# Attention's projections in a four-layer kernel: unstaged value inputs, stores per batch, buffers filled as words, an earlier mask

**Trace summary.** The page is one execution under the profiler, slowest core; times in us unless marked ns, Lnnn a source line. Parts: engine busy times, 40 slices in busy tenths (PEclk is TensorE's granted clock), DMA queues, the critical chain, the costliest instruction groups (busy, mean ns, idle before and its releaser), DMA issues. The chain is left out here.

```text
span 1711.5 us, 25423 instructions
## 1 busy us (share of the span) xinstructions
PE 1339.5 (78%) x7305; PEld 718.4 (42%) x7305; DVE 1244.6 (73%) x2366; ACT 873.4 (51%) x1616; POOL 919.8 (54%) x746
## 2 busy tenths in 40 slices
PE   6838888888788889989354899998998998704627
PEld 2313333333333389889332344443443343303524
DVE  6999999999997552252676988899889886352305
ACT  5746666666665635565232266655655566402310
POOL 1479899998995056334653021123643553775740
PEclk9878999999989979999777899999999999857859
DMA  1029000000000046777324212112211204032325
GB/s 55 0 81 341 20 0 0 0 0 0 0 0 0 0 127 184 215 205 215 101 77 139 60 38 52 31 32 59 63 46 40 64 12 100 11 56 75 92 92 183
DMA packets 124811, 122.66 MB, mean 72 GB/s; under 512 B 30099, under 2 KB 103040, under 8 KB 122297
## 3 DMA queue, kind: packets, MB, share of 16 engines
q1 hardware_dynamic: 102796, 97.47, 20.5%
q0 software_dynamic: 10240, 15.79, 3.2%
q10 hardware_dynamic: 11660, 8.01, 1.6%
HBM read 76.68 MB, written 50.52 MB: 74 GB/s over the span
## 5 line engine op out<-in xcount | busy, mean ns | idle before, releaser
L1964 ACT ACTIVATE t_PT<-t_ps_s 128x1024 f32<-128x1024 f32 (+3 forms) x384 | 294.1, 811 | 230.6 <-PE t_ps_s L2275 229.5
L1989 DVE TENSOR_REDUCE t_negm<-t_ps 128x1 f32<-128x512 f32 (+4 forms) x624 | 368.3, 640 | 52.1 <-PE t_ps L2256 29.8
L464 POOL TENSOR_TENSOR s_HC<-s_H,X 128x1024 f32<-128x1024 f32 x128 | 307.1, 2418 | 39.3 <-DVE s_H L585 29.2
L629 PE MATMUL ps_y<-s_HC,ident 128*128 128x512 f32 x512 | 265.9, 644 | 21.0 <-POOL s_HC L464 19.6
L2256 PE MATMUL t_ps<-heads 128*128 128x512 bf16 (+3 forms) x768 | 233.6, 341 | 41.6 <-DVE t_negm L1989 21.6
L1896 POOL TENSOR_SCALAR_AFFINE_SELECT t_PT<-t_PT 128x512 f32<-128x512 f32 x128 | 84.5, 660 | 310.5 <-ACT t_PT L1964 310.2
L2275 PE MATMUL t_ps_s<-heads 128*128 128x512 bf16 (+3 forms) x768 | 179.4, 327 | 3.8 <-ACT t_PT L1964 2.1
L2290 PE MATMUL t_ps_c<-t_PT,t_VG 128*32 128x512 f32 (+3 forms) x1536 | 163.9, 500 | 1.1 <-ACT t_CT L1926 0.6
L2256 PEld LDWEIGHTS t_ps<-heads 128*128 128x128 bf16 x768 | 73.5, 99 | 204.7 <-DVE t_negm L1989 142.7
L525 ACT ACTIVATE s_dA<-m_DT,s_A 128x512 f32 (+1 forms) x192 | 127.5, 712 | 59.5 <-DVE s_H L585 58.6
L629 PEld LDWEIGHTS ps_y<-s_HC,ident 128*128 128x128 f32 x512 | 95.9, 200 | 123.6 <-issue 67.6
(11 more groups left out here) (326 smaller groups left out, 2343.8 us busy)
## 6 DMA issues: line engine op xcount, KB each, us to landing
f_w<-in_W_dram SPq DMA_DIRECT2D x93, 256.0 KB, 5.2
y_Y<-token_expert_rows SPq DMA_DIRECT2D x8, 1024.0 KB, 11.2
token_expert_rows<-X SPq DMA_DIRECT2D x42, 192.0 KB, 2.6
heads<-q_parts SPq DMA_DIRECT2D x42, 192.0 KB
heads<-k_parts SPq DMA_DIRECT2D x14, 576.0 KB
expert_rows<-X SPq DMA_DIRECT2D x27, 192.0 KB, 2.4
f_XS<-expert_rows SPq DMA_DIRECT2D x19, 256.0 KB
expert_rows_out<-f_YB ACTq DMA_DIRECT2D x19, 256.0 KB
```

The lines of the kernel that those rows point to most:

```text
L464: nc.gpsimd.tensor_tensor(HC[:, g % RING], H[:, g % RING], row_wide(C_sb[:, g % RING, :], 2), ALU.mult).then_inc(s_hc, 2)
L629: nc.tensor.matmul(ps_y[c][:], ident[:], HC[:, g % RING, c, :], start=g == 0, stop=g == N - 1, skip_group_check=True).then_inc(s_y, 1)
L1964: nc.scalar.activation(PT[:, n % RP, 2 * p:2 * p + 2, 0:wd], src, ACT.Exp, scale=DK ** -0.5).then_inc(s_exp, 1)
L1989: nc.vector.tensor_reduce(out, ps_1[use % BANKS1][:, 0:h * width].rearrange("p (h k) -> p h k", h=h), AX.X, ALU.max, negate=True).then_inc ...
```

**Old kernel.**

| what | before |
| --- | --- |
| median of 3 runs | 1711.15 us |
| profiled execution, its time | 1713.43 us |
| profiled execution, its span | 1711.5 us |
| busy: PE, DVE, POOL, ACT | 1339.5, 1244.6, 919.8, 873.4 us |
| projection stage: first matmul | 879.20 us |
| projection stage: last instruction of VectorE begins | 910.05 us |
| attention stage: first instruction of GpSimd | 919.66 us |
| attention stage: first matmul | 922.51 us |

**Reference program.**

```python
q = jnp.einsum('bsd,hdk->bhsk', embeddings, Wq) + bq[None, :, None, :]
k = jnp.einsum('bsd,hdk->bhsk', embeddings, Wk) + bk[None, :, None, :]
v = jnp.einsum('bsd,hdk->bhsk', embeddings, Wv) + bv[None, :, None, :]
scores = jnp.einsum('bhqk,bhsk->bhqs', q, k) / jnp.sqrt(jnp.float32(dk))
causal_mask = jnp.triu(jnp.ones((s, s), dtype=bool), k=1)
scores = jnp.where(causal_mask, jnp.float32(-1000000000.0), scores)
weights = jax.nn.softmax(scores, axis=-1)
ctx = jnp.einsum('bhqs,bhsk->bhqk', weights, v)
concat = ctx.transpose(0, 2, 1, 3).reshape(b, s, d)
return concat @ Wo + bo
```

**Modification.**

- Values are computed from `X2` itself, with no copy into `stage` by GpSimd, and TensorE's loop over the chunks is unrolled.
- `parts` holds two sequences instead of four chunks, in as many bytes. A store moves one part of one operand of a whole sequence: 24 stores of 256 KB instead of 48 of 128 KB, issued after the second chunk of the sequence. The stores' rows in DRAM are 2 KB instead of 1 KB. Chunks 4 and 6 wait for the stores of sequences 0 and 1.
- The K buffers are filled through a 4-byte view, with a word that holds two bf16 ones. Both fills of a head group follow each other at once.
- The f32 mask, its bf16 copy and the bf16 identity are made at the start of the projection stage instead of the start of the attention stage.

```diff
-        stage = sb("stage", [P, 2, CH])
-        parts = sb("parts", [P, RQ, 2, PARTS, CH], BF16)
+        parts = sb("parts", [P, 2, 2, PARTS, SEQ], BF16)
+        own = lambda i, x, a: parts[:, i // 2 % 2, x, a, i % 2 * CH:(i % 2 + 1) * CH]
...
-            for i in range(NCH):
+            for b in range(BATCH):
                 for x in range(2):
-                    sp.wait_ge(s_p2, i * 2 + x + 1)
+                    sp.wait_ge(s_p2, (2 * b + 1) * 2 + x + 1)
                     for a in range(PARTS):
-                        cols = slice(i % 2 * CH, (i % 2 + 1) * CH)
-                        rows = dram["k"][i // 2, a, :, :, cols] if x else dram["q"][i // 2, :, a, :, cols]
-                        sp.dma_start(rows.rearrange("d h t -> h d t"), parts[:, i % RQ, x, a, :]).then_inc(s_d[i % RQ], 16)
+                        rows = dram["k"][b, a] if x else dram["q"][b, :, a]
+                        sp.dma_start(rows.rearrange("d h t -> h d t"), parts[:, b % 2, x, a, :]).then_inc(s_d[b % 2], 16)
...
+            nc.gpsimd.memset(maskf[:], 0.0).then_inc(s_z, 1)
             nc.gpsimd.memset(zero[:], 0.0).then_inc(s_z, 1)
-            for i in range(NCH):
-                if i >= 2:
-                    pool.wait_ge(s_v, i - 1)
-                nc.gpsimd.tensor_copy(stage[:, i % 2, :], chunk(X2, i)).then_inc(s_st, 1)
-
-                if i % 2 == 0:
-                    nc.gpsimd.memset(Q[i // 2][:].rearrange("p j t -> p (j t)").bitcast(F32), 0.0).then_inc(s_q, 1)
-                else:
-                    nc.gpsimd.memset(K[i // 2][:].rearrange("p j t -> p (j t)"), 1.0).then_inc(s_q, 1)
+            pool.wait_ge(s_z, 2)
+            nc.gpsimd.affine_select(out=maskf[:], in_=maskf[:], compare_op=ALU.is_ge, fill=NEG, base=0,
+                                    pattern=[[-1, P]], channel_multiplier=1).then_inc(s_z, 1)
+            for g in range(NG):
+                nc.gpsimd.memset(Q[g][:].rearrange("p j t -> p (j t)").bitcast(F32), 0.0).then_inc(s_q, 1)
+                nc.gpsimd.memset(K[g][:].rearrange("p j t -> p (j t)").bitcast(F32), TWO_ONES).then_inc(s_q, 1)
...
-                if i >= RQ:
-                    act.wait_ge(s_d[i % RQ], i // RQ * 16 * 2 * PARTS)
+                if i >= 4:
+                    act.wait_ge(s_d[i // 2 % 2], 16 * 2 * PARTS)
...
+            dve.wait_ge(s_z, 3)
+            nc.vector.tensor_copy(mask[:], maskf[:]).then_inc(keep["s_mb"], 1)
+            nc.vector.tensor_copy(identb[:], keep["ident"][:]).then_inc(keep["s_mb"], 1)
             for i in range(NCH):
                 split(i, i % 2)
...
-                pe.wait_ge(s_st, i + 1)
                 if past(i):
                     pe.wait_ge(s_vt, i - 1)
                 for t in range(PER):
-                    mm = nc.tensor.matmul(ps_v[k][:, t * P:(t + 1) * P], stage[:, k, t * P:(t + 1) * P], w[2], start=True, stop=True)
+                    mm = nc.tensor.matmul(ps_v[k][:, t * P:(t + 1) * P], X2[:, i * CH + t * P:i * CH + (t + 1) * P], w[2], start=True, stop=True)
                 mm.then_inc(s_v, 1)
-            twos(pe, NCH, project)
+            for i in range(NCH):
+                project(i, i % 2)
...
             nc.gpsimd.memset(VG[:].rearrange("p k t n -> p (k t n)"), 0.0).then_inc(s_m, 1)
-            nc.gpsimd.memset(maskf[:], 0.0).then_inc(s_m, 1)
+            pool.wait_ge(s_m, 1)
+            nc.gpsimd.memset(VG[:].rearrange("p k t (j n) -> p (k t j) n", n=VW)[:, :, DK:DK + 1], 1.0).then_inc(s_m, 1)
             pool.wait_ge(s_m, 2)
-            nc.gpsimd.affine_select(out=maskf[:], in_=maskf[:], compare_op=ALU.is_ge, fill=NEG, base=0,
-                                    pattern=[[-1, P]], channel_multiplier=1).then_inc(s_m, 1)
...
-            dve.wait_ge(s_m, 3)
-            nc.vector.tensor_copy(mask[:], maskf[:]).then_inc(s_mb, 1)
-            nc.vector.tensor_copy(identb[:], ident[:]).then_inc(s_mb, 1)
```

More of the change, by code:

```diff
@@ L1497 @@
 SLOTS = E1 * CAP
-RQ = 4
+TWO_ONES = 1.0019378662109375
 HEADS_AT = (3, 5)
@@ L1518, in attn_project @@
     X2, Vt, Q, K = keep["X2"], keep["Vt"], keep["Q"], keep["K"]
+    maskf, mask, identb = keep["maskf"], keep["mask"], keep["identb"]
     with ExitStack() as ctx:
@@ L1531, in attn_project @@
         s_z, s_zd, s_ps, s_p0, s_r, s_p1, s_p2 = (sem(n) for n in ("zeroed", "zeros_stored", "qk_psum", "part0", "rest", "part1", "part2"))
-        s_st, s_v, s_vt, s_q = sem("staged"), sem("v_psum"), sem("v"), sem("head_buffers")
-        s_d = [sem(f"stored{k}") for k in range(RQ)]
+        s_v, s_vt, s_q = sem("v_psum"), sem("v"), sem("head_buffers")
+        s_d = [sem(f"stored{k}") for k in range(2)]
         ctx.enter_context(nc.allow_non_contiguous_dma(reason="small per-feature vectors"))
@@ L1539, in _ @@
         def _(sp):
-            sp.wait_ge(s_z, 1)
+            sp.wait_ge(s_z, 3)
             sp.dma_start(dram["zeros"].rearrange("r (a n) -> (r a) n", a=GH), zero[0:PARTS * GH, :]).then_inc(s_zd, 16)
-            for i in range(NCH):
+            for b in range(BATCH):
                 for x in range(2):
-                    sp.wait_ge(s_p2, i * 2 + x + 1)
+                    sp.wait_ge(s_p2, (2 * b + 1) * 2 + x + 1)
                     for a in range(PARTS):
-                        cols = slice(i % 2 * CH, (i % 2 + 1) * CH)
-                        rows = dram["k"][i // 2, a, :, :, cols] if x else dram["q"][i // 2, :, a, :, cols]
-                        sp.dma_start(rows.rearrange("d h t -> h d t"), parts[:, i % RQ, x, a, :]).then_inc(s_d[i % RQ], 16)
-            for k in range(RQ):
-                sp.wait_ge(s_d[k], 16 * 2 * PARTS * NCH // RQ)
+                        rows = dram["k"][b, a] if x else dram["q"][b, :, a]
+                        sp.dma_start(rows.rearrange("d h t -> h d t"), parts[:, b % 2, x, a, :]).then_inc(s_d[b % 2], 16)
+            for k in range(2):
+                sp.wait_ge(s_d[k], 16 * 2 * PARTS * BATCH // 2)
         @block.gpsimd
         def _(pool):
+            nc.gpsimd.memset(maskf[:], 0.0).then_inc(s_z, 1)
             nc.gpsimd.memset(zero[:], 0.0).then_inc(s_z, 1)
-            for i in range(NCH):
-                if i >= 2:
-                    pool.wait_ge(s_v, i - 1)
-                nc.gpsimd.tensor_copy(stage[:, i % 2, :], chunk(X2, i)).then_inc(s_st, 1)
-                if i % 2 == 0:
-                    nc.gpsimd.memset(Q[i // 2][:].rearrange("p j t -> p (j t)").bitcast(F32), 0.0).then_inc(s_q, 1)
-                else:
-                    nc.gpsimd.memset(K[i // 2][:].rearrange("p j t -> p (j t)"), 1.0).then_inc(s_q, 1)
+            pool.wait_ge(s_z, 2)
[4 more added lines that the diff above has]
+                nc.gpsimd.memset(K[g][:].rearrange("p j t -> p (j t)").bitcast(F32), TWO_ONES).then_inc(s_q, 1)
             for used in keep["used_too"]:
@@ L1572, in split @@
             def split(i, k):
-                if i >= RQ:
-                    act.wait_ge(s_d[i % RQ], i // RQ * 16 * 2 * PARTS)
+                if i >= 4:
+                    act.wait_ge(s_d[i // 2 % 2], 16 * 2 * PARTS)
                 for x in range(2):
                     act.wait_ge(s_ps, i * 2 + x + 1)
-                    nc.scalar.activation(parts[:, i % RQ, x, 0, :], ps[k][x][:], ACT.Identity, bias=bias[:, x:x + 1]).then_inc(s_p0, 1)
+                    nc.scalar.activation(own(i, x, 0), ps[k][x][:], ACT.Identity, bias=bias[:, x:x + 1]).then_inc(s_p0, 1)
                 for x in range(2):
                     act.wait_ge(s_r, i * 2 + x + 1)
-                    nc.scalar.activation(parts[:, i % RQ, x, 1, :], rest[:, k, x, :], ACT.Copy).then_inc(s_p1, 1)
+                    nc.scalar.activation(own(i, x, 1), rest[:, k, x, :], ACT.Copy).then_inc(s_p1, 1)
             def heads(g):
-                for k in range(2):
-                    act.wait_ge(s_d[k], 16 * 2 * PARTS)
+                act.wait_ge(s_d[0], 16 * 2 * PARTS)
                 act.wait_ge(s_zd, 16)
@@ L1600, in third @@
                     dve.wait_ge(s_p1, i * 2 + x + 1)
-                    nc.vector.tensor_tensor(parts[:, i % RQ, x, 2, :], rest[:, k, x, :], parts[:, i % RQ, x, 1, :], ALU.subtract).then_inc(s_p2, 1)
+                    nc.vector.tensor_tensor(own(i, x, 2), rest[:, k, x, :], own(i, x, 1), ALU.subtract).then_inc(s_p2, 1)
             def split(i, k):
@@ L1605, in split @@
                     dve.wait_ge(s_p0, i * 2 + x + 1)
-                    nc.vector.scalar_tensor_tensor(out=rest[:, k, x, :], in0=ps[k][x][:], scalar=bias[:, x:x + 1], in1=parts[:, i % RQ, x, 0, :],
+                    nc.vector.scalar_tensor_tensor(out=rest[:, k, x, :], in0=ps[k][x][:], scalar=bias[:, x:x + 1], in1=own(i, x, 0),
                                                    op0=ALU.add, op1=ALU.subtract).then_inc(s_r, 1)
@@ L1737, in attend_and_route @@
         mp = sb("mp", [GH * QT, 2, PARTS, P], BF16)
-        maskf = sb("maskf", [P, P])
-        mask = sb("mask", [P, P], BF16)
-        identb = sb("identb", [P, P], BF16)
```

(17 more changed lines are left out.)

**After the run.** Slower: a run takes 0.75% more time than it did.

The changed kernel takes 1724.08 us (median of 10 executions, 1719.84 to 1730.25) against 1711.21 us before (10 executions). The ratio is 1.0075, 95% interval 1.006 to 1.009: slower by about 13 us. The profiled execution has a span of 1725.1 us.

A forecast was written before the change was run, and what follows sets the result against it. The prediction took the last stores' issue and landing, then the wait for the mask, to bound the stage, not any engine's arithmetic. Gains of 2.5 and about 4 us, together 6.5, took 1711.15 to 1704.5 us, 8 in 10 between 1699 and 1710.

The forecast's parts named there:

- At the stage's start the two copies cost VectorE at most 0.4 us: Start of the projection stage: the mask and identity copies to bf16, moved there, take VectorE at most 0.4 us.
- The faster fills and missing copies of GpSimd are off the path: Projection stage: GpSimd's quicker fills and dropped staging copies were claimed not to affect the time, so no gain was counted.
- The mask's gain of 2.5 us: Start of attention: with the mask ready, the 2.85 us before the first score matmul fall to about 0.3 us.
- The 4 us of the stores: End of the projection stage: with half as many stores, the next stage begins at 915 to 916 instead of 919.66.
- The tail behind the last subtraction: End of the projection stage: the last 1.5 MB needs about 5 us, and about 2 us more until seen.
- VectorE's end: Projection stage: VectorE should finish near 908, as chunk 6's wait and the waits for the copies shrink.
- the waits for stored parts: Projection stage, chunk 6: its wait of 2.05 us was claimed to shrink, helping VectorE finish near 908.
- The strongest way to the other side: Chunk 6 and last sequence: later, larger stores wait for full DMA engines, stage ends 3 us later, about 1712 us.
- Attention has nothing that would eat it: Attention, after the projection stage: it starts earlier by the full 6.5 us and loses none of that gain.

**Why the prediction was wrong.**

The forecast was 1704.5 us (1699 to 1710), a gain of 6.5 us: 2.5 at the mask and 4 at the stores. The changed kernel takes 1724.08 us, 1.0075 of the 1711.21 us before.

**The main cause** is where and beside what the mask and the identity are now copied to bf16. Both copies of VectorE stand at the head of its work in the projection stage, and GpSimd now issues its eight fills of the head buffers behind each other without a wait. The copies took 13.95 and 13.88 us instead of about 0.2, and the first of them ended at 895.41 us, with the eighth fill (895.33 us). VectorE works in order, so its first subtraction started 15.54 us after the first matmul instead of 1.99 us. With GpSimd made to wait for the two copies before its fills, and nothing else altered ("the copies ahead" below), the copies took 0.23 and 0.22 us, the stage (from its first matmul to the first score matmul of attention; 43.31 us before the change) fell from 55.44 to 41.01 us, and the kernel took 1711.74 us, 0.9999 of the kernel before (0.9985 to 1.0014).

The Trainium skill, SBUF — State Buffer, section "Who interferes with whom", says that a VectorE cast in a mode that uses two ports and a GpSimd instruction want the same pair of SBUF ports: the one that starts first has it for its whole instruction, and the other fully blocks. The trace agrees on the blocking (13.95 us). But here it outlasted the instruction that started first: that fill ended at 883.11 us, and the copy was held over seven more in a row. It ended in a gap of 0.06 us when the fills were made to wait for each other (copies of 1.73 and 1.66 us, 1712.68 us in all). The Trainium skill says in the same section that an operation with two SBUF inputs does not contend with a GpSimd instruction that only writes: the maximum of each tile with itself, in place of the copy, took 0.29 us beside the unbroken fills, and the kernel 1709.44 us. The ports themselves are in no trace; what the runs show is which of the two operations is held, and until when.

Point by point:

- **"At the stage's start the two copies cost VectorE at most 0.4 us"**: this is the step that failed. The price is that of the copies in their old place (0.23 and 0.22 us), where no fill longer than 0.21 us ran beside them. In the new place they cost 13.55 us. With no fill beside them in the new place they cost nothing: VectorE's first subtraction then starts 1.91 us after the first matmul, against 1.99 us before. The unbroken fills could be read from the diff: before, each fill alternated with a staging copy, from the third chunk on with a wait for TensorE too.
- **"The faster fills and missing copies of GpSimd are off the path"**: this failed with it. GpSimd had nothing urgent to do, but the unbroken run of its fills decided when VectorE could start. The 4-byte fill of K is shorter, 1.80 us instead of 3.51, and the eight fills took 14 us from first to last; that is how long the copies were held.
- **The mask's gain of 2.5 us was right**: the time from the attention stage's first instruction to its first score matmul fell from 2.85 to 0.34 us.
- **The 4 us of the stores did not come**, held copies or not: this term of the sum was mis-sized. With the copies ahead of the fills, the next stage begins 40.66 us after the first matmul; before it was 40.46 us. The tail behind the last subtraction was sized about right (7 us expected, 7.74 measured, 8.32 before). Wrong was VectorE's end: forecast near 908 us, which is 28.8 us behind the first matmul, and measured 32.92 us behind it, against 32.14 before. The prediction had the waits for stored parts shrink. The pauses ahead of the fifth and seventh chunk, in which ScalarE waits for stored parts and issues loads, did not shrink: 3.24 and 2.05 us before, 4.27 and 2.21 us with the copies ahead. Why they did not is not shown by a run of its own: the first store went out 7.81 us after the first matmul instead of 4.69, and the DMA engines were still busy 0.90 and 0.93 of two windows of 10 us. Putting the stores per chunk back, on top of the copies ahead, moved the stage by 0.38 us only (40.63 against 41.01) and the kernel to 1710.5 us (0.9981 of before, 0.9963 to 1.0).
- **The strongest way to the other side** was named as full DMA engines that end the stage 3 us late. The side was right and the cause was not. The stretch from the first subtraction to the end of the last, in which the waits for stores lie, grew by 1.36 us, against the copies' 13.55 us. From the last subtraction to the next stage the changed kernel takes 8.05 us, less than the 8.32 before.
- **"Attention has nothing that would eat it"**: the rest of the span differs by 1.47 us (1669.66 against 1668.19) in one profile each. Over the profiles of the kernel before, the changed one and its four variants it scatters by 10 us (1661.59 to 1671.48), so this step is neither borne out nor refuted.

What the rest of the change is worth by itself is small. With the copies ahead the stage is 2.30 us shorter than before: 2.50 us gained at the mask, 0.20 us lost ahead of it. Of 1711 us that is 0.13%, within the interval of the whole time.

**What to carry to other kernels.**

When an instruction is moved, its duration moves with it only if its new neighbours leave it alone: look at what GpSimd runs beside every VectorE copy from SBUF to SBUF, above all a row of fills with no wait between them (13.95 us here for a copy of 0.23). Put such copies ahead of the fills, as one wait did here for 13.63 us at the head of VectorE's work, or break the row. An engine off the critical path can still put another engine on it, and freeing it of its waits may be what does so.

**What the runs showed that was not expected.**

The kernel before already had two copies of VectorE, in other stages, that ended with a fill of GpSimd beside them, and either would have warned: at 609.16 against 609.00 us, and at 1511.35 against 1511.32 us. The second has a quarter of the mask's elements and took 5.11 us. The operation behind it shows 5.02 us and ends with it: it stood behind the copy in VectorE's queue. VectorE's rows, then GpSimd's:

```profile
...
607.29 1.87 DVE L1126 CAST f_iota<-f_iota_i 128x256 f32<-128x256 int32 x1 [2.19 <-POOL f_blk_i L1024]
...
1506.24 5.11 DVE L2094 CAST t_idxf<-t_idx 128x32 f32<-128x32 uint32 x1
1506.34 5.02 DVE L2095 TENSOR_TENSOR over<-t_LG,t_top 128x256 f32<-128x256 f32 x1
...
```

```profile
...
607.21 1.79 POOL L1025 MEMSET f_b2big<- 128x2048 f32 x1
...
1504.36 6.96 POOL L1909 MEMSET heads<- 128x8192 f32 x1
...
```

Nor is it only copies and fills. In the same trace one of 32 like TENSOR_SCALAR operations of VectorE (128x128, median 0.34 us) took 2.39 us. It started at 1126.38 us, 0.03 us after an addition of GpSimd, and ended at 1128.77, 0.09 us after it.

A held instruction looks busy: the profile counts the wait of 14 us as the copy's own time, VectorE's busy time rose from 1244.6 to 1258.2 us, and the wait shows only in the duration. A copy of 128x128 elements that takes 14 us is the line to look for.
